# First attention of a four-layer cross-attention kernel: another order on TensorE, key sums in eight slots on GpSimd

### Which function is being tuned?

```python
h = jnp.concatenate([x, latents], axis=1)
q = (latents @ q_w + q_b).reshape(b, k_len, NH, DH)
kv = (h @ kv_w + kv_b).reshape(b, p + k_len, NH, DH, 2)
kmat, v = (kv[..., 0], kv[..., 1])
attn = jnp.einsum('bkhd,bnhd->bhkn', q, kmat) / DH
attn = jnp.where(full_mask[:, None, None, :], attn, -jnp.inf)
attn = jax.nn.softmax(attn.astype(jnp.float32), axis=-1)
attn_out = jnp.einsum('bhkn,bnhd->bkhd', attn, v).reshape(b, k_len, H)
attn_out = attn_out @ out_w + out_b + residual
```

### What does the change do?

It reorders TensorE's calls within a step. In even steps the first side job comes ahead of the maxima scores; in odd steps it comes behind them, as before, but now ahead of the context scores, as does a first part of the value products. q and k of later groups move from the first and second pair to the second and third, v from the third to the first. ScalarE takes the context exponential behind the copy of the step's first side job. The key sums get eight slots, four of them in `wprod`, memory that a later layer uses, and all 32 are made on GpSimd, each one step after its exponentials.

```diff
-            keysum = sb0("keysum0", [P, 4, 2, S], F32)
+            keysum_mem = sb0("keysum0", [P, 4, 2, S], F32)
+        keysum = [keysum_mem[:, i] for i in range(4)] + [wprod[:, i // 2, i % 2 * 2:i % 2 * 2 + 2, :] for i in range(4)]
...
-            if g + 3 < GROUPS0 and p in (0, 1):
-                jobs.append(("qk"[p], g + 3))
-            if g % 2 and p == 2 and g + 1 < GROUPS0:
+            if g + 3 < GROUPS0 and p in (1, 2):
+                jobs.append(("qk"[p - 1], g + 3))
+            if g % 2 and p == 0 and g + 1 < GROUPS0:
                 jobs.append(("v", (g + 1) // 2))
...
-        VALUES0 = {1: (0, 3), 2: (3, 5), 3: (5, 8)}
+        VALUES0 = {1: (0, 1, 3), 2: (3, 5), 3: (5, 6, 8)}
...
         def sums_after(step):
-            g, p = divmod(step, PAIRS0)
-            if p == 3:
-                return [step - 3, step - 2, step - 1][:2 if g == GROUPS0 - 1 else 3]
-            return [step - 1] if p == 0 and g else []
+            return [step - 1] if step else []
...
-                            lhs, rhs = ones0[:, k - 5, :], keysum[:, step % 4, k - 5, :]
+                            lhs, rhs = ones0[:, k - 5, :], keysum[step % 8][:, k - 5, :]
...
                 scores0(step)
+                jobs = side0(step)
+                if p % 2 == 0:
+                    for job in jobs[:1]:
+                        side_product0(job, SIDE)
                 for unit in max_units(step):
                     max_scores0(*unit)
+                if p % 2:
+                    for job in jobs[:1]:
+                        side_product0(job, SIDE)
+                if g and p in VALUES0:
+                    values0(g - 1, VALUES0[p][:2])
                 scores_ctx0(step)
-                jobs = side0(step)
-                for job in jobs[:1]:
-                    side_product0(job, SIDE)
-                if g and p in VALUES0:
-                    values0(g - 1, VALUES0[p])
+                if g and p in VALUES0 and len(VALUES0[p]) > 2:
+                    values0(g - 1, VALUES0[p][1:])
                 for job in jobs[1:]:
                     side_product0(job, SIDE)
...
+            def exp_ctx0(step):
+                g, r = divmod(step, PAIRS0)
                 if r % 2:
                     key = ("C", step // 2)
...
                 exp0(step)
-                for job in side0(step):
+                for job in side0(step)[:1]:
+                    side0_copy(job)
+                exp_ctx0(step)
+                for job in side0(step)[1:]:
                     side0_copy(job)
...
                 dve.wait_ge(*narrow.full(key))
+                if g:
+                    dve.wait_ge(*narrow.empty(("ao", 0, *group0(g - 1))))
...
-            for step in (STEPS0 - 2, STEPS0 - 1):
-                for i in range(2):
-                    dve.wait_ge(*quarter.empty(("S", step, i)))
-                dve.wait_ge(*narrow.full(("ao", 0, *group0(GROUPS0 - 2))))
-                e = pair_exp[step % 7].rearrange("p (i kb n) -> p i kb n", i=2, kb=2)
-                v.tensor_tensor(keysum[:, step % 4], e[:, :, 0, :], e[:, :, 1, :], ALU.add).then_inc(summed, 1)
...
-                if g:
-                    pool.wait_ge(*narrow.full(("ao", 0, *group0(g - 1))))
+                if g >= 2:
+                    pool.wait_ge(*narrow.full(("ao", 0, *group0(g - 2))))
...
-                g_.tensor_tensor(keysum[:, step % 4], e[:, :, 0, :], e[:, :, 1, :], ALU.add).then_inc(summed, 1)
+                g_.tensor_tensor(keysum[step % 8], e[:, :, 0, :], e[:, :, 1, :], ALU.add).then_inc(summed, 1)
...
+            sum_keys0(STEPS0 - 1)
```

### Where does the old version spend its time?

How to read it: one execution, slowest core, us unless ns; L and a number is a source line. 1 busy time by engine, 2 the same in 40 slices (tenths; PEclk the granted TensorE clock), 3 DMA queues, 4 the chain that set the end, 5 groups by cost and what they waited for, 6 DMA issues and landing times.

```text
span 775.4 us, 11599 instructions
## 1 busy us (share of the span) xinstructions
PE 668.1 (86%) x4260; PEld 483.4 (62%) x4260; DVE 494.6 (64%) x846; ACT 348.8 (45%) x929; POOL 325.3 (42%) x286
## 2 busy tenths in 40 slices
PE   6669898778959688689999987999999998786798
PEld 5446565446956355457756776774678896354588
DVE  5345677657382999766636687444677674598543
ACT  2043444424112577645647514754762411485411
POOL 4021454625255798755306555002545322386100
PEclk9578999889979999899999999999999998998899
DMA  5876662000006000044430001330000003000000
GB/s 166 223 184 191 186 170 62 2 16 20 1 0 217 1 2 1 1 152 148 136 109 1 0 1 55 109 109 1 2 1 1 1 1 109 0 1 1 1 28 28
DMA packets 40529, 47.23 MB, mean 61 GB/s; under 512 B 5697, under 2 KB 34970, under 8 KB 40346
## 3 DMA queue, kind: packets, MB, share of 16 engines
q1 hardware_dynamic: 38888, 44.98, 19.3%
q10 hardware_dynamic: 1586, 1.51, 0.7%
HBM read 38.24 MB, written 8.13 MB: 60 GB/s over the span
## 4 chain that ended last, share of the span: by engine, by line
PE 55%; DVE 26%; ACT 6%; issue 4%; POOL 4%; DMA 3%; ACTq 1%; SPq 0%; POOLq 0%; DVEq 0%
PE narrow_ps L520 9%; PE wide_ps L864 6%; PE wide_ps L806 6%; PE wide_ps L501 5%; PE wide_ps L847 4%; PE narrow_ps L886 4%; PE narrow_ps L703 3%; DVE mx L1419 3%; DVE scoresb L1415 3%; PE wide_ps L834 2%; PE wide_ps L553 2%; DVE sums L1439 2%; PE wide_ps L481 2%; DVE hidden L1400 2%; DVE xn L1351 2%
## 5 line engine op out<-in xcount | busy, mean ns | idle before, releaser
L1699 POOL TENSOR_TENSOR rstd<-veps,mhalf 128x1 f32<-128x1 f32 x56 | 33.1, 591 | 153.7 <-DVE veps L1343 152.2
L1721 POOL TENSOR_TENSOR probs<-scoresb,rcp 128x1024 f32<-128x1024 f32 x40 | 78.7, 1968 | 27.6 <-DVE rcp L1444 27.6
L520 PE MATMUL narrow_ps<-wstream_r,hidden 128*128 128x256 f32 x576 | 73.3, 289 | 8.2 <-DVE hidden L1400 7.9
L520 PEld LDWEIGHTS narrow_ps<-wstream_r,hidden 128*128 128x128 f32 x576 | 72.3, 196 | 9.5 <-DVE hidden L1400 8.4
L1067 ACT ACTIVATE probsT<-wide_ps 128x1024 f32<-128x1024 f32 x40 | 41.0, 1026 | 69.8 <-PE wide_ps L553 69.7
L553 PE MATMUL wide_ps<-ident,probs 128*128 128x128 f32 x320 | 44.3, 284 | 27.9 <-POOL probs L1721 27.9
L501 PE MATMUL wide_ps<-xq_r,wstream_r 128*128 128x512 f32 x192 | 64.0, 416 | 4.9 <-issue 4.5
L553 PEld LDWEIGHTS wide_ps<-ident,probs 128*128 128x128 f32 x320 | 37.7, 146 | 48.8 <-issue 48.4
L806 PE MATMUL wide_ps<-scoresb_r,probs_r 128*128 128x256 f32 x256 | 55.5, 299 | 7.8 <-DVE wstream_r L1553 5.4
L1695 POOL TENSOR_TENSOR xB<-xB,rows 128x256 f32<-128x256 f32 x40 | 30.2, 764 | 72.8 <-DVE rows L1624 72.1
L1495 DVE TENSOR_REDUCE mx<-wide_ps 128x2 f32<-128x640 f32 x64 | 49.5, 816 | 17.4 <-PE wide_ps L639 17.2
(11 more groups left out here) (189 smaller groups left out, 1575.0 us busy)
## 6 DMA issues: line engine op xcount, KB each, us to landing
wstream<-in_L_xattn_wk SPq DMA_DIRECT2D x8, 512.0 KB, 3.9
wstream<-in_L_xattn_wv SPq DMA_DIRECT2D x8, 512.0 KB, 5.6
wstream<-in_L_xattn_wo SPq DMA_DIRECT2D x8, 512.0 KB, 3.9
qrow<-qscratch SPq DMA_DIRECT2D x16, 192.0 KB
xq<-in_wqT SPq DMA_DIRECT2D x6, 512.0 KB, 5.1
kscratch<-kparts SPq DMA_DIRECT2D x7, 320.0 KB, 2.4
qscratch<-qparts SPq DMA_DIRECT2D x8, 256.0 KB, 3.1
wstream<-in_L_xattn_mlp_w SPq DMA_DIRECT2D x2, 1024.0 KB, 5.4
```

The lines of the kernel that those rows point to most:

```text
L520: m = mm(ps[:, 0:D], hidden[:, ph, f, qoff((q + i) % 4)], w2[pw][:, f, :], start=f == 0 and part == 0, stop=f == NF - 1 and part == 2)
L1699: g.tensor_tensor(rstd[:, q:q + 1], veps[:, q:q + 1], mhalf[:], ALU.pow).then_inc(rstd_ready, 1)
L1721: g.tensor_tensor(probs[:, u % 2, :].rearrange("p (h k) -> p h k", h=16), s3, rcp[:, u % 3, :].unsqueeze(2).broadcast_to([P, 16, T]), ALU. ...
```

### How fast was the old version?

| | us |
|---|---|
| median of 3 runs | 781.18 |
| lowest, highest | 778.38, 783.09 |
| the profiled execution, its own time | 777.35 |
| its span in the trace | 775.4 |
| PE busy (share of the span) | 668.1 (86%) |
| DVE busy | 494.6 (64%) |
| ACT busy | 348.8 (45%) |
| POOL busy | 325.3 (42%) |
| PE's share of the chain that ended last | 55% |
| DVE's share of it | 26% |

### What was expected?

The prediction took the loop over 32 pairs of heads to be bound by PE, losing short waits of its in-order stream. Terms: -6 + 4.3 - 3 - 1 - 1.5 - 1 + 0.2 = -8.0 us, giving 773 us, range 766 to 780.5.

### Faster or slower?

The edit hardly moved the run time (-0.47%).

The change made the kernel faster by about half a per cent: 775.18 us in the median of 17 runs (769.82 to 780.22) against 779.15 us before, measured beside it (775.96 to 783.45, 17 runs). The ratio is 0.9953, with a 95% interval of 0.9930 to 0.9976: 3.7 us less. The prediction was 773 us, 8.0 us less, with a range of 766 to 780.5.

A forecast was written before the change was run, and what follows sets the result against it.

The forecast's parts named there:

- Context scores: At L668, waits on a slot an exponential must empty cost 8.2 us in 16 uses; moving them takes 6 us off.
- The slot of the context exponential: Next step's scores want this slot; 8 value products leave 0.27 us uncovered, 16 times: 4.3 us back.
- The end of the steps: PE waits 3.4 us for the two last key sums on DVE; GpSimd has them ready in time: 3 us off.
- Transposed maxima first: Ahead of the maxima scores, their 5.26 us DMA (main part of L658's 4.8 us wait) starts about 1 us earlier: 1 off.
- the single side slot: The product behind the transposed maxima no longer meets this slot at once: 1.5 of L603's 2.4 us off.
- Maxima scores: In odd steps they come later, behind a side product: 1 of the 2.3 us that L639 waits for DVE.
- The way to the other side: Late context exponential queues behind ACT's side copy and DMA issues; 24 us lost, giving 790 us; chance of over 0.5% slower 0.09.
- the 0.2 us given back: A loss counted where the transposes now wait for a reduction, set against the maxima scores' gain of 1 us.

### Why the forecast had the right sign and twice the size

The main cause of the measured 3.7 us (775.18 us against 779.15, ratio 0.9953): TensorE waits 12.6 us less around the 32 steps (23.4 us before, 10.8 after, in the two profiles), but the order that removes the waits makes its own stream of products longer, since it changes more often between products that use 64 rows, 32 columns or all of the array. In steps 12 to 19, which ran at full clock in both profiles with the same 272 matmul instructions, PE is busy for 30.02 us instead of 27.55. An even step with no wait in it takes 2.61 us instead of 2.28 when the transposed maxima stand between scores and maxima scores, and an odd step takes 5.04 us where one block of value products gives 4.71: 0.33 us for two changes.

Counted in the order of the calls, the 32 steps have 39 such changes more than before (128 against 89, the transposed maxima counted with the value products), 12 of them in steps 12 to 19. At 0.33 us for two this makes 6.4 us, and by the 2.5 us of those eight steps 8.0; both are estimates. 12.6 less 6.4 to 8.0 leaves 4.6 to 6.2 us, where 3.7 were measured with an interval of 1.9 to 5.5. What of the difference is real isn't settled; half-clock stretches, which lie elsewhere in each execution, lengthen products too.

Point by point:

- **Context scores.** It was said that moving them behind the side product takes off 6 of 8.2 us of waits. Right in kind and larger, 7.5 us: 0.7 us was left, and with the context scores alone put back the waits were 8.3 us and the kernel 4.2 us slower at the same clock. What was missing is their price: with the context scores standing between value products, one block of 1.43 us became two of 0.57 and 1.00, and they took 0.44 us themselves instead of 0.23.
- **The slot of the context exponential.** The forecast took 4.3 us back because 8 value products were to cover 0.48 of the 0.75 us that the exponential and its handing over take. This step failed. It read "x24" in the chain as 24 products, but a value product, with float32 operands, is two instructions here (512 of them for 256 products), and 24 are the 12 products of three chunks; a scores product, whose operands the program declares as float32r, is one (128 for 128). The 8 products show as "x16" and take 1.00 us, which covers the exponential; only three such waits, of 2.0 us in all, were left. With all value products put ahead of the context scores there were 14 waits and 10.9 us, nearly 0.8 us each, so the mechanism and the 0.75 us are borne out (no row of before had given the 0.15 us of handing over in it), and only the cover was wrong.
- **The end of the steps.** 3 us were forecast for key sums on GpSimd, "idle by then". By the profile the last value product starts 8.4 us behind the last scores product instead of 10.8: 2.4 us with both parts of the change, 1.3 with the sums alone (and with both parts but the context scores put back). GpSimd was idle but not free: in program order the sums stood behind a reciprocal root that waited 3.43 us for DVE. With the sums put first the wait of 1.5 us went, and the kernel took 772.4 us, 1.3 us less at the same clock, which is within the noise.
- **Transposed maxima first.** A gain of 2.5 us was forecast (1 us for the DMA, 1.5 us for the single side slot). The waits did fall, by 1.7 and 1.5 us with this part alone, but 0.33 us was paid in each even step that has transposes, maxima scores and value products, and the kernel stayed at 1.0007 of before. With the transposes put back in the new order (key sums first) the kernel took 3.7 us less at the same clock. This is the step that failed in its mechanism: the forecast moved products about as if each had a fixed length.
- **Maxima scores.** 1 us less of waiting for DVE was forecast; it went up from 2.3 to 3.9 us. DVE's 1.8 us reciprocal at the end of a group stands before the next reductions; that a PE with fewer stops gets there sooner is a likely reason, not a shown one.
- **The way to the other side**, context exponentials so late behind ACT's side copies that the next scores lose 24 us, did not show: those waits came to 2.0 us. Its sum was off as well: the savings that the forecast lists, less the 0.2 us given back, are 12.3 us and not some 15, so that 24 us of loss would have given 793 us and not 790.

So errors of opposite sign met. The waits fell by 12.6 us in all where the forecast had 8.0, mostly because 4.3 us were counted for a wait that came to 2.0 and because the context scores and the DMA of the maxima gave more than forecast; and 6 to 8 us were not counted for a longer stream of products. That the time fell within the range is in part luck.

### What carries over to other kernels?

A wait filled by reordering is worth its length less what the new order costs the engine itself. Where products of several tile shapes share TensorE, as here, keep those of one shape side by side, count the changes of shape before and after, and compare the same steps at the same clock. Count instructions per product before a row's "xN" is used for cover. When work moves to an idle engine, look at what stands before it in that engine's program: idle time in front of an instruction that waits for another engine (3.43 us here) is not free for what stands behind it.

### What did the runs show of the hardware that was not expected?

- Two more changes of tile shape on TensorE cost 0.33 us at full clock, in even steps (2.28 to 2.61, 2.62 to 2.29) and odd ones (5.04 to 4.71), about 0.17 us for each change, and 0.45 us for two at half clock (4.68 against 4.23 us for the same step).
- A product with float32 operands shows as two TensorE instructions, one with float32r operands as one (512 for 256 value products, 128 for 128 scores products).
- Between 140 and 160 us of after PE was busy for 18.95 of 20 us, and the granted clock was 0.52 nonetheless. Before the fall at about 141 us TensorE had waited 1.1 us in two waits, behind a reciprocal of 1.77 us; why the clock took 20 us to rise again isn't settled. From run to run of this kernel the mean clock went from 0.942 to 0.928, and the time with it from 769.8 to 780.2 us.
- Filling 7.4 us of idle time at the start with transposes kept the clock up from 15 to 25 us (1.00 against 0.79) and changed the kernel's time by nothing that could be measured (1.0018, 0.9990 to 1.0046).
